# Two states of a selective scan moved from the scan loop into the feed-forward block ahead of it

## The chip, the cores and the metric

The kernel runs on one core of a Trainium2 chip. The metric is the time of one execution on the device, in microseconds. Before the change the median of three executions is 419.0 us (418.51 to 420.48).

## What is computed

For two batches of 1024 tokens by 128 channels, all in float32:

```python
x = x + mamba(layernorm(x))
x = x + ffn(layernorm(x))
x = x + attention(layernorm(x))      # softmax over the query axis
x = x + ffn(layernorm(x))            # the same weights again
```

The part that the change touches is the selective scan inside `mamba`, with 256 inner channels `e` and 16 states `n`:

```python
dA  = exp(delta[t, e] * A[e, n])                       # decay
h   = dA * h + (delta[t, e] * u[t, e]) * B[t, n]       # drive: du * B
y_e = sum over n of h * C[t, n]; y = (y + u * D) * silu(z); out = y @ W_out
```

The feed-forward block is `hidden = x @ W1 + b1`, then `relu(hidden + coef * sin(...))`, then `@ W2 + b2`.

## The kernel before

**Tiling.** The 256 inner channels lie on 128 partitions in two halves (`h`), time along the free axis. The sequence of a batch is cut into two chunks of 512, so that there are four chunks, `q` = 0 to 3; chunks 0 and 1 are batch 0, chunks 2 and 3 batch 1. One chunk is 16 states of two halves, 32 scans.

**One state** passes five engines. ScalarE's `decays` (L726) writes exp(delta * a) into a PSUM bank. TensorE's `b_row` (L1460) copies the row of B of that state to all partitions of the one bank `BB` by a selecting matmul; for that B is kept as three bfloat16 parts in `b3` (high, middle, low), which steps `b3_high`, `b3_rest`, `b3_mid`, `b3_sub`, `b3_low` make on ScalarE and TensorE. VectorE's `drive` (L1026) multiplies that bank by `du` = delta * u into one of four slots of `dbu`; for the second half of states 3, 5, ... 15 GpSimd makes the drive instead, from rows of B that a DMA has broadcast (L542). VectorE's `scan` (L1043) reads decays and drive and writes one of four slots of `hs`. GpSimd's `products` (L536) multiplies `hs` by the row of C (broadcast by DMA into `c_all`), and TensorE's `y_sum` (L1466) adds the product into the bank of y, `YY` + half, by an identity matmul. The slots tie them: a scan waits for the product of two states before, a product for the sum of two states before.

**Order.** Each engine has its program written out by hand. After chunks 0 and 1, whose work beside the scan stands in the table `BESIDE` (one entry for each state), the feed-forward block of batch 0 follows (`ffn((0, 1), aside)`): eight units in turns; turn `n` starts unit `n` and finishes unit `n - 1`. In a unit TensorE multiplies (L1519), ScalarE makes turns (L748) and whole turns (L753), VectorE their difference (L1102), ScalarE the sine (L757), VectorE the product with the coefficient (L1110) and the relu (L1116), TensorE the second product (L1537); each four units end in an addition on VectorE (L1122). `aside(n, j)` puts other work between: on VectorE the gate of chunk 1 (L1068) in turn 1, the addition of the projected y (L1083) and moments (L924, L928, L909) in turn 2, the normalisation of half 1 in turn 3, and at (9, 0) `first_drive(NCH)`, the drive of state 0 of chunk 2. Units 4 to 7 need half 1 normalised and turned. The banks of the block's second products are those of y, so that y's sums for chunk 2 wait until both halves are read (`out_read`, 2).

**The loop after it** has m = 0 to 31 for the states of chunks 2 and 3. In state m VectorE makes the drive of the next state, then the scans of this one. Beside it runs the attention of batch 0, one key tile at a time: scores on TensorE at the states in `KEY`, row maximum one state later (L1148), softmax on ScalarE and transposes two later, the product with the values three or more later. The loop's first states also hold key and value matmuls (`k_folded`, `values`) and `half_turn`. `state` keeps the last column of each scan of chunk 2 for chunk 3 (L731).

```python
KEY = (4, 7, 10, 14, 17, 21, 24, 27)
POOL_STATES = tuple(range(NPT - 1, NST, 2))
...
g.tensor_tensor(prod[:, sl, :], hs[:, sl, :], c_row, ALU.mult)                      # L536
v_.tensor_tensor_scan(hs[:, sl, :], ps[:, DA + h, :], dbu[:, sl, :], initial, ...)  # L1043
```

GpSimd's program between the loops is `root(ROOTS_FIRST + 1)` (an inverse root for half 1), `normalise(2)` and `normalise(3)` (L497 to L509). SyncE issues the loads of C and B for each chunk in order (L443 to L456).

Of the kernel before, what the change touches and what calls it, by code (L numbers as in the profile page):

```python
# [56 lines left out]
def convolved(k, h):  # L57
# [35 lines left out]
    [("b3_rest", 2)],  # L93
    [("b3_mid", 2), ("b3_sub", 2), ("z", 2, 0), ("z", 2, 1), ("b3_high", 3)],
    [("b3_low", 2)] + outs("z", 2) + [("z", 3, 0), ("du", 2)],
    [("z", 3, 1), ("half_turn", 0)],
    outs("z", 3) + [("half_turned", 0), ("b3_rest", 3)],
    [("b3_mid", 3), ("b3_sub", 3)],
    [("b3_low", 3)],
# [12 lines left out]
KEY = (4, 7, 10, 14, 17, 21, 24, 27)  # L112
# [53 lines left out]
def build(nc, hidden, norm_w, w_in, conv_w, w_x, w_dt, b_dt, a_log, d_param, w_out,  # L166
          w_q, w_k, w_v, w1, b1, phases, q_real, q_imag, w2, b2, out):
    with ExitStack() as ctx:
# [89 lines left out]
        pT = delta[:, :, :, :].rearrange("p b h (i d) -> p b h i d", d=P)  # L258
        vt = ebuf[:, :].rearrange("p (i d) -> p i d", d=D)
# [54 lines left out]
        dA_ready = sem("dA_ready")  # L314
        B_ready = sem("B_ready")
# [63 lines left out]

        def b3_full(k):  # L380

            return xdb[:, cols(k)]
# [28 lines left out]
        def _(sp):  # L411
# [24 lines left out]
            for q in range(BATCH * NCH):  # L436
# [5 lines left out]
                sp.wait_ge(c_stored, 32 * (q + 1))  # L442
                for g in range(NST // 2):  # L443
# [21 lines left out]
        def _(pool):  # L465
# [134 lines left out]
        def _(act):  # L600
# [35 lines left out]
            def step(name, k, *args):  # L636
# [12 lines left out]
                elif name == "half_turned":  # L649
                    half_turned(k)  # L650
                elif name in ("x_out", "z_out"):
# [67 lines left out]
            def decays(q, i, r):  # L719
# [3 lines left out]
                for h in range(EH):  # L723
                    if not (q == 0 and is0(i) and r == 0):
                        act.wait_ge(h_ready, k + (h - 1))
                    s.activation(ps[:, DA + h, :], delta[:, b, h, c * CH:(c + 1) * CH], ACT.Exp,  # L726
                                 scale=a_sb[:, h, bass.ds(i * NPT + r, 1)]).then_inc(dA_ready, 1)
                    if c == 0 and not (is0(i) and r == 0):

                        sl = (2 * r + h - 2) % SLOTS  # L730
                        s.copy(state[:, bass.ds(i * (2 * NPT) + (2 * r + h - 2), 1)], hs[:, sl, CH - 1:CH])  # L731

# [82 lines left out]
            def aside(n):  # L815
# [10 lines left out]
            for m in range(2 * NST):  # L826
                q, n = NCH + m // NST, m % NST
                if n == 0:
# [4 lines left out]
                if m == 0:  # L833
                    half_turned(2)
                elif m == 1:
                    kv_copy(0, 0, 0)
                    kv_copy(0, 0, 1)
                elif m == 2:
                    half_turned(3)
                elif m == 3:  # L840
                    kv_copy(0, 1, 0)
                elif m == 4:
# [57 lines left out]
        def _(dve):  # L900
# [128 lines left out]
            def scan(q, i, r):  # L1029
# [3 lines left out]
                for h in range(EH):  # L1033
# [5 lines left out]
                    dve.wait_ge(dA_ready, k + (h + 1))  # L1039
# [3 lines left out]
                    v_.tensor_tensor_scan(hs[:, sl, :], ps[:, DA + h, :], dbu[:, sl, :], initial, ALU.mult, ALU.add)\  # L1043
# [200 lines left out]
            def aside(n, j):  # L1244
# [14 lines left out]
            for m in range(2 * NST):  # L1259
# [485 lines left out]
```

## Time and profile before

| what | value |
|---|---|
| median of three executions | 419.0 us |
| the profiled execution, in all | 419.18 us |
| its span, first to last instruction | 417.4 us |
| VectorE busy | 355.2 us |
| mean granted TensorE clock | 0.98 |
| chunk 1's last scan begins | 149.09 us |
| feed-forward block of batch 0, on VectorE | 152.5 to 185.9 us |
| loop over chunks 2 and 3, on VectorE | 185.9 to 306 us |

All stretches of time are counted from the span's start. Engines in the rows: PE is TensorE, DVE VectorE, ACT ScalarE, POOL GpSimd, SPq the queue of SyncE's transfers. A timeline row gives the start, the time from the first start to the last end, the engine, the line and the operation, output and inputs with their shapes, and how many such instructions it merges (x2); in brackets stands the idle time of the engine ahead of it and what ended it. Instructions of one engine overlap a little, so that a row's length is slightly over the distance to the next.

### The profile page before, as it was taken

What the parts mean: (1) busy time and instruction counts of PE and PEld (TensorE: products, weight loads), DVE (VectorE), ACT (ScalarE), POOL (GpSimd) and SP (SyncE); (2) the same over time, 40 slices, a digit from 0 to 9 for tenths busy, and PEclk for the clock granted to TensorE, in tenths of its full rate; (3) what the DMA queues carried; (4) which work ended last, traced back from release to release, by engine and by line L of the source; (5) the groups of instructions that cost most, each with busy time, mean ns of one, the idle gap of its engine ahead of it and who ended that gap; (6) DMA issues with size and microseconds to landing.
All of it is one profiled execution on the core that took longest, in us unless ns stands there. A gap on an engine that the chain in (4) does not pass through costs nothing. (4 is left out here: it accounts for less than half of the span.)

```text
span 417.4 us, 4870 instructions
## 1 busy us (share of the span) xinstructions
PE 358.4 (86%) x1402; PEld 206.9 (50%) x1402; DVE 355.2 (85%) x619; ACT 257.4 (62%) x456; POOL 244.5 (59%) x243
## 2 busy tenths in 40 slices
PE   1949979989998896858899979989898987999984
PEld 1314434433532344553455545645566765677863
DVE  5898898979899968689999999999988997555675
ACT  2466799657677667546666645446585785544672
POOL 6227988877699971049999848979951410003000
PEclk9969999999999999789999999999999999999999
DMA  6444343449033236001221272000000000000001
GB/s 170 119 151 146 132 153 107 152 139 184 8 127 115 66 113 166 6 0 49 75 79 50 103 156 70 3 0 0 2 0 1 27 0 2 26 1 2 2 0 50
DMA packets 19770, 28.68 MB, mean 69 GB/s; under 512 B 2400, under 2 KB 7328, under 8 KB 19744
## 3 DMA queue, kind: packets, MB, share of 16 engines
q1 hardware_dynamic: 19744, 28.38, 23.4%
q8 instruction: 11, 0.18, 0.2%
q14 instruction: 15, 0.12, 0.1%
HBM read 27.06 MB, written 1.31 MB: 68 GB/s over the span
## 5 line engine op out<-in xcount | busy, mean ns | idle before, releaser
L536 POOL TENSOR_TENSOR prod<-hs,c_all 128x512 f32<-128x512 f32 x128 | 161.4, 1285 | 37.9 <-DVE hs L1043 27.3
L1466 PE MATMUL ps<-prod,ident 128*128 128x512 f32 x256 | 122.9, 598 | 4.1 <-POOL prod L536 2.7
L726 ACT ACTIVATE ps<-delta,a_sb 128x512 f32<-128x512 f32 x128 | 87.7, 690 | 57.3 <-DVE hs L1043 56.6
L1043 DVE TENSOR_TENSOR_SCAN hs<-ps,state,dbu 128x512 f32<-128x512 f32 x64 | 78.3, 1266 | 4.5 <-issue 2.4
L497 POOL TENSOR_TENSOR rstd<-var_eps,minus_half 128x4 f32<-128x4 f32 (+1 forms) x15 | 17.1, 1143 | 110.4 <-DVE var_eps L909 102.4
L1043 DVE TENSOR_TENSOR_SCAN hs<-ps,dbu 128x512 f32<-128x512 f32 x64 | 74.4, 1205 | 4.7 <-ACT ps L726 4.5
L1466 PEld LDWEIGHTS ps<-prod,ident 128*128 128x128 f32 x256 | 47.1, 190 | 54.2 <-issue 32.9
L1026 DVE TENSOR_TENSOR dbu<-ps,du 128x512 f32<-128x512 f32 x100 | 64.7, 677 | 4.9 <-PE ps L1460 2.9
L1537 PE MATMUL ps<-w_sb,u 128*128 128x128 f32 x256 | 37.0, 290 | 10.5 <-DVE u L1116 10.3
L1460 PE MATMUL ps<-b,bsel 128*128 128x512 bf16 x64 | 24.8, 387 | 24.4 <-DVE dbu L1026 22.8
L1537 PEld LDWEIGHTS ps<-w_sb,u 128*128 128x128 f32 x256 | 33.9, 201 | 21.8 <-DVE u L1116 18.0
L1519 PE MATMUL ps<-xnT,w_sb 128*128 128x512 f32 x64 | 37.7, 686 | 3.3 <-DVE u L1110 1.7
L542 POOL TENSOR_TENSOR dbu<-b_rows,du 128x512 f32<-128x512 f32 x28 | 35.5, 1270 | 0.0
L1584 PEld LDWEIGHTS ps<-ebuf,delta 128*128 128x128 f32 x256 | 30.8, 192 | 8.0 <-issue 7.4
L1110 DVE SCALAR_TENSOR_TENSOR u<-delta,coef,ps 128x512 f32<-128x512 f32 x32 | 23.9, 746 | 10.5 <-ACT delta L757 10.0
L1584 PE MATMUL ps<-ebuf,delta 128*128 128x128 f32 x256 | 31.5, 276 | 0.3 <-issue 0.3
L757 ACT ACTIVATE delta<-s2buf 128x512 f32<-128x512 f32 x32 | 20.1, 630 | 18.0 <-DVE s2buf L1102 17.9
L780 ACT ACTIVATE zs<-ps,negm 128x1024 f32<-128x1024 f32 x16 | 17.8, 1116 | 21.1 <-DVE negm L1148 21.1
L1565 PE MATMUL ps<-xnT,du 128*128 128x512 f32 x64 | 30.0, 592 | 0.0
L1102 DVE SCALAR_TENSOR_TENSOR s2buf<-s2buf,sbuf_ 128x512 f32<-128x512 f32 x32 | 23.8, 743 | 6.6 <-ACT s2buf L753 6.6
L1422 PE MATMUL ps<-xnT,wconv 128*128 128x512 f32 x56 | 27.9, 625 | 0.0
L1460 PEld LDWEIGHTS ps<-b,bsel 128*128 128x128 bf16 x64 | 6.3, 98 | 41.7 <-DVE dbu L1026 35.4
(145 smaller groups left out, 475.1 us busy)
## 6 DMA issues: line engine op xcount, KB each, us to landing
c_all<-bc_scratch SPq DMA_DIRECT2D x32, 512.0 KB, 3.7
b_rows<-bc_scratch SPq DMA_DIRECT2D x4, 1280.0 KB, 12.9
b_rows<-bc_scratch SPq DMA_DIRECT2D x4, 512.0 KB, 5.5
out_dram<-x_tok SPq DMA_DIRECT2D x4, 256.0 KB, 2.3
x_tok<-ttn_a_hidden_states_dram SPq DMA_DIRECT2D x2, 256.0 KB, 2.9
hs<-in_L_attn_a_conv_w_dram SPq DMA_DIRECT2D x1, 512.0 KB, 4.4
x_tok<-ttn_a_hidden_states_dram SPq DMA_DIRECT2D x1, 512.0 KB, 4.2
w_sb<-in_L_ffn_W_dram SPq DMA_DIRECT2D x2, 256.0 KB, 3.9
```

The source lines that it names most:

```text
L536: g.tensor_tensor(prod[:, sl, :], hs[:, sl, :], c_row, ALU.mult).then_inc(prod_ready, 1)
L542: g.tensor_tensor(dbu[:, SLOTS - 1, :], b_rows[:, row, :], du[:, b, 1, c * CH:(c + 1) * CH], ALU.mult)\
L726: s.activation(ps[:, DA + h, :], delta[:, b, h, c * CH:(c + 1) * CH], ACT.Exp, scale=a_sb[:, h, bass.ds(i * NPT + r, 1)]).then_inc(dA_read ...
L1026: v_.tensor_tensor(dbu[:, (2 * r + h) % SLOTS, :], ps[:, BB, :], du[:, b, h, c * CH:(c + 1) * CH], ALU.mult)\
L1043: v_.tensor_tensor_scan(hs[:, sl, :], ps[:, DA + h, :], dbu[:, sl, :], initial, ALU.mult, ALU.add)\
L1422: ins = mm(ps[:, bank, :], wconv_v[:, tap, h, :], xnT[:, b, tap + c * CH:tap + (c + 1) * CH], start=(tap == 0), stop=(tap == KCONV - 1))
L1460: mm(ps[:, BB, :], flat(bsel[:, bass.ds(i * NPT + r, 1), :]), b3[:, b, c * CH:(c + 1) * CH], start=True, stop=True).then_inc(B_ready, 1)
L1466: mm(ps[:, YY + h, :], ident[:, :], prod[:, (2 * r + h) % SLOTS, :], start=is0(i) and r == 0, stop=True, skip_group_check=True).then_inc(y ...
L1519: mm(ps[:, UP[(U - first) % 3], :], w1_v[:, U % FC, :], xT_of(b)[:, cols(h)], start=True, stop=True).then_inc(hid_in_psum, 1)
L1537: ins = mm(ps[:, SUM[g_ % 2], i * D:(i + 1) * D], act_sb[:, U % SLOTS, i * P:(i + 1) * P], w2_sb[:, f, :], start=False, stop=(f == FC - 1) ...
L1565: ins = mm(ps[:, bank + t, :], kt, xT_of(b)[:, t * CH:(t + 1) * CH], start=True, stop=True)
L1584: ins = mm(ps[:, bank, 0:D], pT[:, J // TILES, par, i, :], vt[:, i, :], start=(i == 0), stop=(i == TILES - 1))
```

## The change

The first two states of chunk 2 are worked inside the feed-forward block. ScalarE computes their four decays during chunk 1 (`early`, 0 and 1) into SBUF: those of state 0 into the part of `du`, those of state 1 into the part of `zs` that chunk 0 no longer needs. A DMA broadcasts the two rows of B into `ebuf`, and GpSimd makes all four drives behind its last product of chunk 1. VectorE scans state 0 at (4, 1) and state 1 at (9, 0), there behind the drive of state 2 in place of state 0's. GpSimd's products of the two states stand ahead of `normalise(2)` and `normalise(3)`. The loops start at m = 2; TensorE adds state 0's products and fills the bank for state 3's drive between block and loop. The steps `b3_mid`, `b3_sub`, `b3_low` of chunk 3 move later, the last two into the block. `KEY` is set anew, and the side work of m = 0 to 4 goes to m = 2 to 6.

```diff
-    [("b3_rest", 2)],
+    [("b3_rest", 2), ("early", 0)],
...
-    [("z", 3, 1), ("half_turn", 0)],
+    [("z", 3, 1), ("half_turn", 0), ("early", 1)],
     outs("z", 3) + [("half_turned", 0), ("b3_rest", 3)],
-    [("b3_mid", 3), ("b3_sub", 3)],
-    [("b3_low", 3)],
+    [],
+    [("b3_mid", 3)],
...
-KEY = (4, 7, 10, 14, 17, 21, 24, 27)
+KEY = (6, 9, 12, 15, 18, 21, 24, 27)
+EARLY = 2
...
+        early_rows = ebuf[:, :].rearrange("p (r t) -> p r t", t=CH)
...
+        def is_early(q, i, r):
+            return q == NCH and is0(i) and r < EARLY
+
+        def decay_of(q, i, r, h):
+            if is_early(q, i, r):
+                return (du, zs)[r][:, 0, h, 0:CH]
+            return ps[:, DA + h, :]
...
+                if q == NCH:
+                    src = bc_dram[b, 0:EARLY, c * CH:(c + 1) * CH].partition_broadcast(P)
+                    sp.dma_start(early_rows[:, :, :], src).then_inc(early_loaded, 16)
...
+            pool.wait_ge(early_loaded, 16)
+            pool.wait_ge(du_ready, NCH + 1)
+            pool.wait_ge(h_ready, STEPS * NCH)
+            for r in range(EARLY):
+                for h in range(EH):
+                    g.tensor_tensor(dbu[:, 2 * r + h, :], early_rows[:, r, :], du[:, 1, h, 0:CH], ALU.mult).then_inc(dbu_ready, 1)
             root(ROOTS_FIRST + 1)
+            products(NCH, 0, 0)
             normalise(2)
+            products(NCH, 0, 1)
             normalise(3)
-            for m in range(2 * NST):
+            for m in range(EARLY, 2 * NST):
...
+            def early_decays(r):
+                act.wait_ge(side_copied, DONE["dt1", NCH])
+                if r == 0:
+                    act.wait_ge(dbu_ready, STEPS)
+                    act.wait_ge(pool_dbu_ready, len(POOL_STATES))
+                else:
+                    act.wait_ge(y2_ready, EH)
+                for h in range(EH):
+                    s.activation(decay_of(NCH, 0, r, h), delta[:, 1, h, 0:CH], ACT.Exp, scale=a_sb[:, h, r:r + 1]).then_inc(early_decay, 1)
...
+                elif n == 2:
+                    step("b3_low", NCH + 1)
                 elif n == 4:
                     half_turned(1)
             ffn((0, 1), aside)
             exp_tables()
             act.wait_ge(q_ready, 2 * FC)
-            for m in range(2 * NST):
+            first_states()
+            for m in range(EARLY, 2 * NST):
...
-                    dve.wait_ge(dA_ready, k + (h + 1))
+                    if is_early(q, i, r):
+                        dve.wait_ge(early_decay, 2 * r + h + 1)
+                    else:
+                        dve.wait_ge(dA_ready, k + (h + 1))
...
+                elif (n, j) == (4, 1):
+                    scan(NCH, 0, 0)
                 elif (n, j) == (9, 0):
-                    first_drive(NCH)
+                    drive(NCH, 0, EARLY)
+                    scan(NCH, 0, 1)
             ffn((0, 1), aside)
             half_norm(3)
-            for m in range(2 * NST):
+            for m in range(EARLY, 2 * NST):
...
                 if (n, j) == (0, 0):
                     y_sum(NCH - 1, NST // NPT - 1, NPT - 1)
+                    step("b3_sub", NCH + 1)
...
-                    b_row(NCH, 0, 0)
+                    b_row(NCH, 0, EARLY)
             ffn((0, 1), aside, EH * NCH, (2, 3))
             half_turn(2)
+            pe.wait_ge(out_read, 2)
+            pe.wait_ge(y2_ready, EH * NCH)
+            y_sum(NCH, 0, 0)
+            b_row(NCH, 0, EARLY + 1)
-            for m in range(2 * NST):
+            for m in range(EARLY, 2 * NST):
```

## Rows read from the trace of the kernel before

**Rows 1.** Busy table of the page: busy us (share of the span) and instructions

```profile
PE 358.4 (86%) x1402; PEld 206.9 (50%) x1402; DVE 355.2 (85%) x619; ACT 257.4 (62%) x456; POOL 244.5 (59%) x243
```

**Rows 2.** Stretches of the span (stretch, length, busy of each engine, clock, DMA share, GB/s)

```profile
146.00:182.00 36.00, 29.38 (x112) 18.86 (x111) 25.91 (x54) 23.64 (x34) 13.49 (x15) 0.86 0.29 83
...
192.80:243.00 50.20, 47.71 (x177) 25.01 (x175) 49.17 (x59) 32.64 (x75) 47.19 (x38) 1.00 0.25 82
...
262.00:305.00 43.00, 39.25 (x170) 23.34 (x169) 42.63 (x67) 22.35 (x36) 39.03 (x41) 1.00 0.00 1
```

**Rows 3.** Timeline of VectorE, 182 to 244: start, us, instruction, idle time before

```profile
182.54 1.29 DVE L1026 TENSOR_TENSOR dbu<-ps,du 128x512 f32<-128x512 f32 x2 [0.72 <-PE ps L1460]
183.75 0.68 DVE L1122 TENSOR_TENSOR x_tok<-ps,x_tok 128x512 f32<-128x512 f32 x1
...
185.93 1.29 DVE L1026 TENSOR_TENSOR dbu<-ps,du 128x512 f32<-128x512 f32 x2
187.14 2.33 DVE L1043 TENSOR_TENSOR_SCAN hs<-ps,dbu 128x512 f32<-128x512 f32 x2
189.38 1.26 DVE L1026 TENSOR_TENSOR dbu<-ps,du 128x512 f32<-128x512 f32 x2
190.56 2.33 DVE L1043 TENSOR_TENSOR_SCAN hs<-ps,dbu 128x512 f32<-128x512 f32 x2
192.81 0.67 DVE L1026 TENSOR_TENSOR dbu<-ps,du 128x512 f32<-128x512 f32 x1
...
243.02 1.29 DVE L1026 TENSOR_TENSOR dbu<-ps,du 128x512 f32<-128x512 f32 x2 [0.94 <-PE ps L1460]
```

**Rows 4.** Timeline of VectorE inside the feed-forward block of batch 0

```profile
152.52 2.16 DVE L1102 SCALAR_TENSOR_TENSOR s2buf<-s2buf,sbuf_ 128x512 f32<-128x512 f32 x1 [0.97 <-ACT s2buf L753]
...
156.16 0.49 DVE L1116 TENSOR_SCALAR u<-u,b_sb 128x512 f32<-128x512 f32 x1
156.56 1.28 DVE L1068 TENSOR_TENSOR y<-ps,zs 128x512 f32<-128x512 f32 x2
...
170.91 0.69 DVE L1102 SCALAR_TENSOR_TENSOR s2buf<-s2buf,sbuf_ 128x512 f32<-128x512 f32 x1 [3.00 <-ACT s2buf L753]
```

**Rows 5.** Timeline of GpSimd, 149 to 220

```profile
149.19 4.95 POOL L536 TENSOR_TENSOR prod<-hs,c_all 128x512 f32<-128x512 f32 x4
162.35 1.38 POOL L497 TENSOR_TENSOR rstd<-var_eps,minus_half 128x4 f32<-128x4 f32 x1 [8.22 <-DVE var_eps L909]
...
186.10 1.01 POOL L497 TENSOR_TENSOR rstd<-var_eps,minus_half 128x4 f32<-128x4 f32 x1 [5.26 <-DVE var_eps L909]
...
189.49 4.96 POOL L536 TENSOR_TENSOR prod<-hs,c_all 128x512 f32<-128x512 f32 x4
...
219.41 2.49 POOL L536 TENSOR_TENSOR prod<-hs,c_all 128x512 f32<-128x512 f32 x2 [0.42 <-DVE hs L1043]
```

**Rows 6.** Timeline of VectorE, three operations beside GpSimd's products

```profile
124.39 1.52 DVE L1083 TENSOR_TENSOR x_tok<-y,x_tok 128x512 f32<-128x512 f32 x1
...
295.04 0.84 DVE L909 TENSOR_SCALAR var_eps<-mv 128x4 f32<-128x4 f32 x1
...
306.35 1.09 DVE L1102 SCALAR_TENSOR_TENSOR s2buf<-s2buf,sbuf_ 128x512 f32<-128x512 f32 x1
```

**Rows 7.** The instructions of line 1102: durations in ns, lowest, median, highest

```profile
L1102 DVE SCALAR_TENSOR_TENSOR s2buf<-s2buf,sbuf_ x32: 658/684/2159, 152.5 to 410.0; 128x512 f32<-128x512 f32 x32
```

**Rows 8.** Timeline of TensorE, the sums of chunk 1's last state

```profile
154.40 1.88 PE L1466 MATMUL ps<-prod,ident 128*128 128x512 f32 x4
```

**Rows 9.** Timeline of ScalarE, decays of chunk 1

```profile
129.86 0.69 ACT L726 ACTIVATE ps<-delta,a_sb 128x512 f32<-128x512 f32 x1 [1.09 <-DVE hs L1043]
...
139.56 0.69 ACT L726 ACTIVATE ps<-delta,a_sb 128x512 f32<-128x512 f32 x1 [0.91 <-DVE hs L1043]
```

**Rows 10.** Timeline of VectorE, the scans of chunk 1's last state

```profile
149.09 2.46 DVE L1043 TENSOR_TENSOR_SCAN hs<-ps,state,dbu 128x512 f32<-128x512 f32 x2 [1.90 <-ACT ps L726]
```

**Rows 11.** DMA issues of the page: engine, count, KB each, median us to landing

```profile
c_all<-bc_scratch SPq DMA_DIRECT2D x32, 512.0 KB, 3.7
```

More of the change, by code:

```diff
@@ L314, in build @@
         dA_ready = sem("dA_ready")
+        early_decay = sem("early_decay")
+        early_loaded = sem("early_loaded")
         B_ready = sem("B_ready")
@@ L650, in step @@
                     half_turned(k)
+                elif name == "early":
+                    early_decays(k)
                 elif name in ("x_out", "z_out"):
@@ L726, in decays @@
                     s.activation(ps[:, DA + h, :], delta[:, b, h, c * CH:(c + 1) * CH], ACT.Exp,
-                                 scale=a_sb[:, h, bass.ds(i * NPT + r, 1)]).then_inc(dA_ready, 1)
+                                 scale=a_sb[:, h, bass.ds(i * NPT + r, 1)])\
+                        .then_inc(dA_ready, EARLY * EH + 1 if (q, i, r, h) == (NCH, 0, EARLY, 0) else 1)
                     if c == 0 and not (is0(i) and r == 0):
@@ L731, in decays, with first_states @@
                         s.copy(state[:, bass.ds(i * (2 * NPT) + (2 * r + h - 2), 1)], hs[:, sl, CH - 1:CH])
+            def early_decays(r):
[7 more added lines that the diff above has]
+                    s.activation(decay_of(NCH, 0, r, h), delta[:, 1, h, 0:CH], ACT.Exp, scale=a_sb[:, h, r:r + 1]).then_inc(early_decay, 1)
+            def first_states():
+                act.wait_ge(h_ready, STEPS * NCH + EH)
+                for h in range(EH):
+                    s.copy(state[:, h:h + 1], hs[:, h, CH - 1:CH])
             def last_states(q):
@@ L825, in _ @@
             act.wait_ge(q_ready, 2 * FC)
-            for m in range(2 * NST):
+            first_states()
+            for m in range(EARLY, 2 * NST):
                 q, n = NCH + m // NST, m % NST
-                if n == 0:
+                if m in (EARLY, NST):
                     act.wait_ge(du_ready, q + 1)
@@ L832, in _ @@
                     last_states(q - 1)
-                if m == 0:
+                if m == 2:
                     half_turned(2)
-                elif m == 1:
+                elif m == 3:
                     kv_copy(0, 0, 0)
                     kv_copy(0, 0, 1)
-                elif m == 2:
+                elif m == 4:
                     half_turned(3)
-                elif m == 3:
+                elif m == 5:
                     kv_copy(0, 1, 0)
-                elif m == 4:
+                elif m == 6:
                     kv_copy(0, 1, 1)
@@ L1042, in scan @@
                     initial = 0.0 if c == 0 else state[:, bass.ds(i * (2 * NPT) + (2 * r + h), 1)]
-                    v_.tensor_tensor_scan(hs[:, sl, :], ps[:, DA + h, :], dbu[:, sl, :], initial, ALU.mult, ALU.add)\
+                    v_.tensor_tensor_scan(hs[:, sl, :], decay_of(q, i, r, h), dbu[:, sl, :], initial, ALU.mult, ALU.add)\
                         .then_inc(h_ready, 1)
@@ L1460, in b_row @@
                 mm(ps[:, BB, :], flat(bsel[:, bass.ds(i * NPT + r, 1), :]), b3[:, b, c * CH:(c + 1) * CH],
-                   start=True, stop=True).then_inc(B_ready, 1)
+                   start=True, stop=True).then_inc(B_ready, EARLY + 1 if (q, i, r) == (NCH, 0, EARLY) else 1)
             def y_sum(q, i, r):
@@ L1630, in _ @@
                     half_turn(5)
-                if m == 1:
-                    pe.wait_ge(out_read, 2)
                 scan_state(q, n // NPT, n % NPT)
-                if m == 0:
+                if m == 2:
                     k_folded(0, 0)
                     values(0, 0)
-                elif m == 1:
+                elif m == 3:
                     half_turn(3)
-                elif m == 2:
+                elif m == 4:
                     k_folded(0, 1)
-                elif m == 3:
+                elif m == 5:
                     values(0, 1)
```

## The prediction

> **What bounds the kernel now.** I began with the busy table: VectorE stands at 85% of the span and GpSimd at 59% [rows 1]. That mean mixes stages, so the table of stretches came next [rows 2]. In the feed-forward block of batch 0 (146 to 182) VectorE works 25.91 of 36 us and waits for the rest. From 192.8 to 243, the scan of chunk 2, it works 49.17 of 50.2, TensorE 47.71, GpSimd 47.19: all three are nearly full, and VectorE is the fullest. From 262 to 305 VectorE has 42.63 of 43. The timeline of VectorE shows it without a gap from 182.54 through 192.81 [rows 3]; the first wait after that, 0.94 us, is at 243.02. So a microsecond taken from VectorE between 183 and 305 reaches the end, as long as TensorE and GpSimd follow; one that is put into a hole of the feed-forward block is free. The hole that matters is the 3.00 us of idle time ahead of 170.91 [rows 4]. The clock there is low (0.86 over the stretch, against 1.00 in the scan [rows 2]).
>
> **What leaves the loop.** States 0 and 1 of chunk 2 begin at 185.93 (two drives, two scans) and 189.38 (the same); the drive of state 3 follows at 192.81 [rows 3]. In the new order the loop begins with that drive, since states 0 and 1 are done and state 2's drive takes the place of the first one at 182.54. That is 192.81 - 185.93 = 6.88 us less: 4 scans and 4 drives. Two row-selecting matmuls of TensorE (L1460) go as well; all the sums of products stay.
>
> **What comes back in the block.** One state of scans takes 189.38 - 187.14 = 2.24 us. State 0 is scanned in turn 4, between the last relu of the first four units and the unit that waits for the turned half: in the 3.00 us hole. Cost 0, and 2.24 if the hole closes. State 1 is scanned at turn 9 behind the drive, ahead of the last addition (183.75): nothing hides it, +2.24. Both scans now read their decays from SBUF and not from PSUM. No row has such a scan; drives with one PSUM input and plain products of two SBUF inputs cost about the same here, and I keep 2.24.
>
> **TensorE's first row.** Behind the block TensorE waits for both outputs to be read, then adds the products of state 0 and only then fills the bank for state 3's drive. The last addition starts at 183.75 + 2.24 = 185.99 and ends near 186.67. A state's sums take 1.88 for four matmuls [rows 8]; with one more, put at 0.4 from these four, the bank is full at about 188.9. VectorE comes to the drive at 185.93 + 2.24 = 188.17. So a new wait of +0.7 (0.3 to 1.2). Up to here: -6.88 + 2.24 + 0.7 = -3.9.
>
> **GpSimd's four drives.** They run right after the last product of chunk 1, which ends at 149.19 + 4.95 = 154.14 [rows 5], and take 4 x 1.24 = 5.0 us, to 159.1 and a bit over. GpSimd was idle there (8.22 us before its root at 162.35), so for its own queue they cost nothing: the root of half 1 is still due later. Their rows of B come by one more broadcast load of the size of one of C's, 3.7 us [rows 11], issued with chunk 2's stores long before. But VectorE has them beside it. At 152.52 its two-SBUF-input operation took 2.16 us, where the median of its line is 0.68 [rows 7], and ended some 0.5 us after GpSimd's last product (154.14) did [rows 4, 5]: held to 154.0, then run. The same is seen at 124.39 (1.52 us), at 306.35 (1.09) and with a tensor_scalar on 4 columns at 295.04 (0.84) [rows 6]. In three of these the hold fits the rest of the GpSimd instruction then running (at most 1.24); the one at 152.52 let an end near 152.9 pass. In the new block the relu of unit 0 (156.16) and unit 1's operation behind the gate fall among the four drives. VectorE's held operation ends near 154.65, drives then start every 1.24, the relu wants 156.16 and gets 157.1: +0.9. It stands directly ahead of the gate (156.56), and gate, projection, addition and normalisation are the chain to the 3.00 us hole, so that all of it moves. Bounds: 0 (the relu falls between) and 2.9 (let in at 159.1, after all four).
>
> The Trainium skill, "SBUF — State Buffer", section "Who interferes with whom", says that VectorE with two SBUF inputs, or in a two-port mode, and a GpSimd operation that reads SBUF share one port pair as an exclusive lock, kept by the first for its whole instruction. By that rule, which three of the four rows fit and the one at 152.52 exceeds, the hold ends with one drive and the sum keeps +0.9. The rule speaks against this change, since drives and early scans alike now have two SBUF inputs.
>
> **State 0's products.** They are ready for GpSimd from 169 on, but state 0's second scan follows the first without a gap, so I take them to start as it ends, near 170.1. Then the first product runs to 171.3 and unit 4's operation, wanted at 170.91 [rows 4], waits: +0.4 (0 to 1.6, a second product included). State 1's products run from 186.0; behind them come state 3's pool drive and the normalisation, whose variance on VectorE may be held (0.84 at 295.04), under the +0.7 already counted; without that cover it costs 0.7 or so.
>
> **GpSimd and TensorE in the loop.** Before, GpSimd is busy without a pause from 186.10, or 189.49, to 219.41 [rows 5]. In the new order it does products and drive of state 1 (3 x 1.24 = 3.7, from 186.0 to 189.7, both shifted by the same +1.3) and then the normalisation (189.49 - 186.10 = 3.4): state 2's product starts at 194.4 against 195.6 (189.49 + 5 x 1.24), only 1.2 earlier, while VectorE is 2.6 earlier. VectorE had over a microsecond in hand there; by my count of slots some 0.2 to 0.3 us is left at states 8 and 9. For TensorE the key tiles now come every three states. Its own work from 192.8 to 243 was 1.46 us under VectorE's (47.71 against 49.17 [rows 2]), and three tiles and a fourth's scores lie in chunk 2 as before, with the third tile's values moved past its end, as one row maximum of VectorE is. I take +0.4 for both (0 to 2).
>
> **Edits at nothing.** Four early decays on ScalarE, 0.69 each: the first pair falls in the hole of 1.09 before 129.86, the second in 0.91 before 139.56 [rows 9], and their successors are not yet wanted; without those holes 1.4 each. The cast of B's middle part now stands behind state 15's decays, so the wait of 1.90 at 149.09 [rows 10] goes; yet GpSimd is the later one there (no pause from 149.19 to 154.14), and the gate waits for its last product, by way of sums that end at 154.40 + 1.88 [rows 8]. Gain 0, up to 0.3. The low part's cast stands ahead of unit 2's turns; unit 1's sine waits longer for VectorE anyway. Two state copies lie in ScalarE's idle time.
>
> **Sum.** -3.9 + 0.9 + 0.4 + 0.4 = -2.2. The profiled execution took 419.18 in all, 0.2 above the median of 419.0; I put the difference on the median: **416.8**.
>
> **Rivals.**
> A, this sum: 416.8, own range 415.7 to 417.9. Chance 0.40.
> B, light contention: VectorE's operations fall between GpSimd's, and only the loop's terms are left, -3.9 + 0.4 = -3.5: 415.5. For it: the median of the line shows no hold at all [rows 7]. Against: the drives leave no gaps. Chance 0.20.
> C, GpSimd or TensorE becomes the bound in chunk 2: GpSimd is only 1.2 earlier, and the closer key tiles load TensorE; the gain in the loop is cut to the lesser figure, about -0.6 with a small wait: 418.4. Against: from 262 to 305 both had about 4 us to spare [rows 2]. Chance 0.19.
> D, the slower side: VectorE is locked out of the port until GpSimd has run dry, as the row at 152.52 did past one instruction's end. Price: 2.9 at the relu, 1.6 at unit 4, and 0.8 at the variance before state 3's drive, 5.3 - 3.9 = +1.4: 420.4. It decides from the point where holds sum to over 3.9; the waits of C on top (up to 2) give 422. Chance 0.16.
> E, the change gives nothing, since the hole of 3.00 has another bound behind it (the state 0 scan costs 2.24 after all, with A's terms): about 419.0. Chance 0.05.
>
> **How the numbers follow.** About 0.5% (2.1 us) is what a measurement of this kernel can tell from no change; faster means under 416.9, slower over 421.1. A lies on the border and I give it two thirds to faster, as B is whole: 0.27 + 0.20 = 0.47. D gives 0.12 of its 0.16 to slower, once the waits of C join. The rest, 0.41, is within. The range goes from -4.3 (the first-row wait at 0.3 and no other cost) to D's sum: 414.7 to 420.4.
>
> **What would show it.** Right: two scans in the former hole before unit 4 and that hole down to under 1 us; no drives ahead of two of the four scans; the drive of state 3 at about 190.2; a relu or unit-1 operation of VectorE stretched beside GpSimd's drives near 156; no wait of VectorE over 0.5 us in chunk 2 but the first-row one. Wrong: such operations stretched by several us (D); waits for L1466, L1460 or for products between 195 and 243 that sum to over 1 us (C); no stretched operation (B); a wait as long as before ahead of unit 4, on top of the scans (E). I am also wrong if waits of 1 us or more come up after 262.

## The result, and the profile after

The changed kernel takes **425.31 us** (median of 4 executions, 424.12 to 425.95), the kernel before beside it 419.74 (4 executions, 418.51 to 421.16): a ratio of 1.0117, 95% interval 1.009 to 1.0145. It is slower by 5.6 us (3.8 to 6.1). The prediction said 416.8 and, at its worst, 420.4.

The profiled execution took 425.32 in all (span 423.5, mean granted clock 0.963). Executions of one and the same kernel differ here in how chunk 0 comes through, and by some 2 us from there on. In the first profile of before, chunk 1's last scan begins at 149.09, in another execution of that kernel (below, 421.26 us, span 419.5, clock 0.972) at 151.53. The changed kernel's profile has the later start, so I compare it with that second execution.

VectorE in the changed kernel's timeline, from chunk 1's last scan to the drive of state 3 (`remote`: the profile names no releaser):

```profile
151.43 1.28 DVE L1094 TENSOR_TENSOR_SCAN hs<-ps,state,dbu 128x512 f32<-128x512 f32 x1 [0.89 <-POOL dbu L559]
154.06 7.69 DVE L1153 SCALAR_TENSOR_TENSOR s2buf<-s2buf,sbuf_ 128x512 f32<-128x512 f32 x1 [1.34 <-ACT s2buf L798]
162.44 0.75 DVE L1161 SCALAR_TENSOR_TENSOR u<-delta,coef,ps 128x512 f32<-128x512 f32 x1 [0.70 <-ACT delta L802]
...
163.63 1.28 DVE L1119 TENSOR_TENSOR y<-ps,zs 128x512 f32<-128x512 f32 x2
...
166.55 0.75 DVE L1161 SCALAR_TENSOR_TENSOR u<-delta,coef,ps 128x512 f32<-128x512 f32 x1 [1.05 <-ACT delta L802]
...
175.62 2.33 DVE L1094 TENSOR_TENSOR_SCAN hs<-du,dbu 128x512 f32<-128x512 f32 x2
178.60 0.97 DVE L1153 SCALAR_TENSOR_TENSOR s2buf<-s2buf,sbuf_ 128x512 f32<-128x512 f32 x1 [0.65 <-ACT s2buf L798]
...
190.89 1.29 DVE L1074 TENSOR_TENSOR dbu<-ps,du 128x512 f32<-128x512 f32 x2 [1.03 <-remote]
...
196.43 0.32 DVE L957 TENSOR_SCALAR var_eps<-mv 128x4 f32<-128x4 f32 x1
197.35 0.69 DVE L1074 TENSOR_TENSOR dbu<-ps,du 128x512 f32<-128x512 f32 x1 [0.61 <-PE ps L1514]
```

GpSimd in the same execution:

```profile
151.34 4.97 POOL L553 TENSOR_TENSOR prod<-hs,c_all 128x512 f32<-128x512 f32 x4
156.24 4.95 POOL L602 TENSOR_TENSOR dbu<-ebuf,du 128x512 f32<-128x512 f32 x4
...
176.97 3.73 POOL L553 TENSOR_TENSOR prod<-hs,c_all 128x512 f32<-128x512 f32 x2 [5.43 <-issue]
...
193.39 3.33 POOL L553 TENSOR_TENSOR prod<-hs,c_all 128x512 f32<-128x512 f32 x2 [4.51 <-DVE hs L1094]
196.67 1.28 POOL L559 TENSOR_TENSOR dbu<-b_rows,du 128x512 f32<-128x512 f32 x1
```

The row to see is L1153 at 154.06. The line's median is 0.68 us, as before [rows 7]; this one, the first operation of the block, took 7.69. It counts as busy, so no wait shows it, and the busy table hides it in a sum. It ended at 161.75, 0.56 after GpSimd's last early drive (156.24 + 4.95 = 161.19), just as the operation of 2.16 in [rows 4] ended behind the last product. VectorE was held through two products and all four new drives.

VectorE in the execution of before with the later start:

```profile
151.53 2.46 DVE L1043 TENSOR_TENSOR_SCAN hs<-ps,state,dbu 128x512 f32<-128x512 f32 x2 [1.91 <-ACT ps L726]
154.96 2.15 DVE L1102 SCALAR_TENSOR_TENSOR s2buf<-s2buf,sbuf_ 128x512 f32<-128x512 f32 x1 [0.97 <-ACT s2buf L753]
157.81 0.75 DVE L1110 SCALAR_TENSOR_TENSOR u<-delta,coef,ps 128x512 f32<-128x512 f32 x1 [0.70 <-ACT delta L757]
...
184.68 1.29 DVE L1026 TENSOR_TENSOR dbu<-ps,du 128x512 f32<-128x512 f32 x2 [0.63 <-PE ps L1460]
...
194.94 0.66 DVE L1026 TENSOR_TENSOR dbu<-ps,du 128x512 f32<-128x512 f32 x1
```

Four marks in the two timelines give the account, each the difference of two starts:

| mark | before | after | later by | of it new |
|---|---|---|---|---|
| unit 0's product with the coefficient | 157.81 | 162.44 | 4.63 | +4.63, the hold |
| the drive at (9, 0) | 184.68 | 190.89 | 6.21 | +1.58, the rest of the block |
| the drive of state 3 | 194.94 | 197.35 | 2.41 | -3.80, the four scans and drives that left the loop |
| first operation behind chunk 3 | 308.46 | 312.22 | 3.76 | +1.35, waits in the loop |

Leaving the loop gave back 3.80 of the 3.9 that were forecast. The block gave away 6.21, and the change comes out at +3.8 by these marks and +4.0 by the spans.

Two things are to be seen in the stretch of the 1.58. TensorE, with the relu late, first idles and then runs at a lower clock. Timeline of TensorE, after:

```profile
158.40 0.39 PE L1457 MATMUL ps<-b,minus_ident 64*128 64x512 bf16 x1
163.24 2.10 PE L1573 MATMUL ps<-xnT,w_sb 128*128 128x512 f32 x2 [4.45 <-DVE u L1161]
165.13 2.62 PE L1563 MATMUL ps<-wout_sb,y 128*128 128x128 f32 x16
```

Windows of the same profile (stretch, length, busy of PE, PEld, DVE, ACT, POOL, granted clock, DMA share, GB/s):

```profile
158.80:163.20 4.40, 0.00 (x0) 0.00 (x0) 3.69 (x2) 1.42 (x2) 2.40 (x2) 0.99 0.81 180
163.20:168.00 4.80, 4.76 (x21) 3.54 (x22) 3.16 (x6) 4.72 (x8) 0.00 (x0) 0.65 0.77 198
168.00:175.00 7.00, 3.01 (x20) 2.24 (x20) 6.30 (x20) 3.85 (x6) 1.38 (x1) 0.88 0.04 11
175.00:180.00 5.00, 4.98 (x11) 2.95 (x12) 3.89 (x5) 2.49 (x4) 3.03 (x2) 0.50 0.00 0
```

The second execution of before, same columns:

```profile
163.00:170.00 7.00, 3.00 (x18) 2.25 (x17) 6.26 (x21) 3.98 (x6) 1.38 (x1) 0.78 0.59 152
170.00:175.00 5.00, 5.00 (x14) 2.82 (x15) 1.21 (x3) 2.84 (x5) 0.00 (x0) 0.63 0.05 13
```

In the changed kernel the granted clock is at full speed (2.4 GHz) while TensorE stands idle, and averages 0.65 right behind, where it is full of work: most of that stretch goes at the lower level (1.2 GHz), as does the whole of 175 to 180. Two matmuls of L1573 take 2.10 and not 1.25 as in the second execution of before. That one has a stretch at the lower level in this block too (0.78 over 163 to 170, 0.63 over 170 to 175), where its unit 4 begins. The second thing is ScalarE: the cast that `b3_low` of chunk 3 puts into turn 2 stands ahead of unit 1's sine, and VectorE waits 1.05 for that where it waited 0.70.

### The profile page after: what moved, and what is told of

It reads as the page before. It is cut to its first block and busy times, and to the rows that moved or that the text cites. A ratio compares the mean times of both kernels' runs of the same rounds, so it can differ in the third digit from the quotient of the medians.

```text
span 423.5 us, 4855 instructions
## 1 busy us (share of the span) xinstructions
PE 361.3 (85%) x1387; PEld 209.0 (49%) x1400; DVE 359.6 (85%) x615; ACT 256.5 (61%) x456; POOL 251.2 (59%) x247
## 5 line engine op out<-in xcount | busy, mean ns | idle before, releaser
L553 POOL TENSOR_TENSOR prod<-hs,c_all 128x512 f32<-128x512 f32 x128 | 163.5, 1303 | 50.4 <-DVE hs L1094 35.2
L1520 PE MATMUL ps<-prod,ident 128*128 128x512 f32 x256 | 125.8, 609 | 10.2 <-POOL prod L553 3.6
L753 ACT ACTIVATE ps<-delta,a_sb 128x512 f32<-128x512 f32 x124 | 85.0, 690 | 53.7 <-DVE hs L1094 52.3
L1094 DVE TENSOR_TENSOR_SCAN hs<-ps,dbu 128x512 f32<-128x512 f32 x60 | 69.8, 1204 | 5.4 <-ACT ps L753 4.7
L1074 DVE TENSOR_TENSOR dbu<-ps,du 128x512 f32<-128x512 f32 x96 | 62.1, 675 | 7.4 <-PE ps L1514 4.5
L1591 PE MATMUL ps<-w_sb,u 128*128 128x128 f32 x256 | 38.0, 296 | 11.4 <-DVE u L1167 11.0
L1591 PEld LDWEIGHTS ps<-w_sb,u 128*128 128x128 f32 x256 | 34.8, 205 | 22.6 <-DVE u L1167 18.7
L1573 PE MATMUL ps<-xnT,w_sb 128*128 128x512 f32 x64 | 38.3, 696 | 7.8 <-DVE u L1161 6.2
L1514 PE MATMUL ps<-b,bsel 128*128 128x512 bf16 x49 | 19.6, 400 | 16.4 <-DVE dbu L1074 15.0
L1153 DVE SCALAR_TENSOR_TENSOR s2buf<-s2buf,sbuf_ 128x512 f32<-128x512 f32 x32 | 29.5, 923 | 4.6 <-ACT s2buf L798 4.6
L793 ACT ACTIVATE sbuf_<-ps,b_turns 128x512 f32<-128x512 f32 x32 | 21.8, 680 | 9.6 <-PE ps L1573 9.5
```

The costliest lines, as they stand in the source:

```text
L1074: v_.tensor_tensor(dbu[:, (2 * r + h) % SLOTS, :], ps[:, BB, :], du[:, b, h, c * CH:(c + 1) * CH], ALU.mult)\
L1094: v_.tensor_tensor_scan(hs[:, sl, :], decay_of(q, i, r, h), dbu[:, sl, :], initial, ALU.mult, ALU.add)\
L1153: v_.scalar_tensor_tensor(part[:, sl, :], whole[:, sl, :], ROUND, turn[:, sl, :], ALU.subtract, ALU.subtract)\
L1520: mm(ps[:, YY + h, :], ident[:, :], prod[:, (2 * r + h) % SLOTS, :], start=is0(i) and r == 0, stop=True, skip_group_check=True).then_inc(y ...
L1573: mm(ps[:, UP[(U - first) % 3], :], w1_v[:, U % FC, :], xT_of(b)[:, cols(h)], start=True, stop=True).then_inc(hid_in_psum, 1)
L1591: ins = mm(ps[:, SUM[g_ % 2], i * D:(i + 1) * D], act_sb[:, U % SLOTS, i * P:(i + 1) * P], w2_sb[:, f, :], start=False, stop=(f == FC - 1) ...
```

## The experiments

**Theory Q** stands in the expectations. It is about the port that the prediction names under GpSimd's four drives. By the theory, VectorE's operation with two SBUF inputs can enter only where GpSimd's next instruction still has something to wait for when the running one begins; instructions whose waits are all met ahead follow each other with the port in hand. Against it stood that the hold lasts as long as GpSimd has work at all, or that the time was lost elsewhere.

### The four drives with waits between them

Each waits for the end of the instruction ahead of it, the first for the last product.

```diff
             pool.wait_ge(h_ready, STEPS * NCH)
+            pool.wait_ge(prod_ready, STEPS * NCH)
             for r in range(EARLY):
                 for h in range(EH):
+                    if r or h:
+                        pool.wait_ge(dbu_ready, STEPS * NCH + 2 * r + h)
```

> The changed kernel, but GpSimd starts its first early drive only when its last product is complete, and each further drive only when the one before it is complete. Same work, same engine, same place. Theory Q (VectorE gets the shared port only when GpSimd's next instruction still waits for something at the moment when the running one begins; with all waits met ahead, GpSimd passes the port from one instruction to the next): VectorE's first operation of the block, 7.69 us in the changed kernel, gets in behind the last product and takes 2.5 to 3 us; later operations beside the drives are held for at most one drive, 1.24 us each. The kernel takes 421.5 to 423, 3 to 4 us less than the changed one. Rival P (GpSimd wins the port by priority as long as it has work): still 7 us or more, and no gain. Rival N (the 7.69 us are something else): no change either.

416.94 us (10 executions), before 419.22 (24), ratio 0.9969 [0.994, 0.9998]. VectorE:

```profile
154.26 2.80 DVE L1156 SCALAR_TENSOR_TENSOR s2buf<-s2buf,sbuf_ 128x512 f32<-128x512 f32 x1 [1.34 <-ACT s2buf L801]
...
158.54 1.28 DVE L1170 TENSOR_SCALAR u<-u,b_sb 128x512 f32<-128x512 f32 x1
```

GpSimd:

```profile
151.54 4.97 POOL L553 TENSOR_TENSOR prod<-hs,c_all 128x512 f32<-128x512 f32 x4
156.68 6.07 POOL L605 TENSOR_TENSOR dbu<-ebuf,du 128x512 f32<-128x512 f32 x4 [0.17 <-POOL prod L553]
```

The four drives still run, even longer (6.07 with the gaps), and the hold falls from 7.69 to 2.80: to the gap at 156.5 and no further. The relu then loses 0.8 beside a drive (1.28 for 0.49): that is the +0.9 of the prediction, where it was expected. Not the drives' work but their chain without a gap held VectorE.

The median gains more than expected (421.5 to 423). The profiled execution itself took 421.10, with a wait of 1.72 at the drive of state 3, so that this trace serves for the hold and not for the median.

### The four drives behind the block's own steps

They wait for ScalarE's and VectorE's parts of units 0 and 1, so that each starts when VectorE has passed.

```diff
                 for h in range(EH):
+                    pool.wait_ge(*((part_ready, 1), (act_ready, 1), (part_ready, 2), (part_ready, 2))[2 * r + h])
```

> The changed kernel, with each early drive of GpSimd put behind a step of VectorE, so that it falls where VectorE works with one SBUF input or waits: the first behind unit 0's difference, the second behind unit 0's relu, the third and fourth behind unit 1's difference. If the hold of 7.69 us is the whole loss of the block, that operation takes 2.2 to 3 us, nothing else in turns 1 and 2 is over 1.2 us, and the kernel gains about 4.9 us on the changed one: 420 to 421, equal to the kernel before within 0.5%, or better by up to 1.5. If the loss lies elsewhere (TensorE's clock, ScalarE's new work), it stays above 423.

417.65 us (10), ratio 0.9959 [0.9941, 0.9978]. VectorE:

```profile
154.22 2.80 DVE L1154 SCALAR_TENSOR_TENSOR s2buf<-s2buf,sbuf_ 128x512 f32<-128x512 f32 x1 [1.34 <-ACT s2buf L799]
157.72 0.75 DVE L1162 SCALAR_TENSOR_TENSOR u<-delta,coef,ps 128x512 f32<-128x512 f32 x1 [0.70 <-ACT delta L803]
158.51 0.49 DVE L1168 TENSOR_SCALAR u<-u,b_sb 128x512 f32<-128x512 f32 x1
...
160.11 0.80 DVE L1154 SCALAR_TENSOR_TENSOR s2buf<-s2buf,sbuf_ 128x512 f32<-128x512 f32 x1
...
184.04 1.28 DVE L1075 TENSOR_TENSOR dbu<-ps,du 128x512 f32<-128x512 f32 x2
```

With the hold of the drives gone (the one of the products, 2.80, stays) the change is a small gain, where it was a loss of 1.2%. The expectation, 420 to 421, counted the hold alone. The trace shows what came on top: against the changed kernel, unit 0's product with the coefficient is 4.72 earlier and the drive at (9, 0) 6.85 (184.04 for 190.89). So more than the hold goes with it. Waits in the loop were nearly those of the changed kernel: 0.29, 0.52, 1.43, and 0.61 at the drive of state 3. This kernel and the one with waits between the drives cannot be told apart in time: their intervals overlap.

### The kernel before with four products more

The cost alone: before, with four GpSimd operations of two SBUF inputs, results unused, behind its last product.

```diff
+            pool.wait_ge(h_ready, STEPS * NCH)
+            for j in range(SLOTS):
+                g.tensor_tensor(dbu[:, j, :], delta[:, 1, j % EH, 0:CH], u[:, 1, j % EH, 0:CH], ALU.mult).then_inc(extra_made, 1)
             root(ROOTS_FIRST + 1)
...
                 elif (n, j) == (9, 0):
+                    dve.wait_ge(extra_made, SLOTS)
                     first_drive(NCH)
```

> The kernel before, with nothing of the change but four GpSimd products of two SBUF operands, 128x512 each, behind its last product of chunk 1, into the drive slots, which the kernel overwrites later (the results are not used). If the hold alone makes the loss: VectorE's first operation of the block takes 7 to 7.7 us and the kernel 4.5 to 5.5 us more than before, 424 to 425. If the loss needs the rest of the change (early scans, decays in SBUF, the moved steps), less than 2 us more than before.

427.96 us (4), ratio 1.0191 [1.0159, 1.0222]. VectorE:

```profile
151.55 2.46 DVE L1047 TENSOR_TENSOR_SCAN hs<-ps,state,dbu 128x512 f32<-128x512 f32 x2 [1.89 <-ACT ps L730]
154.98 7.04 DVE L1106 SCALAR_TENSOR_TENSOR s2buf<-s2buf,sbuf_ 128x512 f32<-128x512 f32 x1 [0.97 <-ACT s2buf L757]
162.71 0.75 DVE L1114 SCALAR_TENSOR_TENSOR u<-delta,coef,ps 128x512 f32<-128x512 f32 x1 [0.70 <-ACT delta L761]
...
191.42 1.29 DVE L1030 TENSOR_TENSOR dbu<-ps,du 128x512 f32<-128x512 f32 x2 [1.20 <-PE ps L1465]
```

The start is that of the second execution of before to 0.02 us. The hold adds 4.90 (162.71 - 157.81), and by the drive at (9, 0) it is 6.74 (191.42 - 184.68): 1.84 more in the rest of the block, with nothing of the change in it. The clock goes as in the changed kernel, 0.64 over 163.2 to 168 and 0.50 over 175 to 180. The time lay above the expected 424 to 425, mostly by this after-effect. Against before, this kernel loses 8.7 us and the changed kernel 5.6: all the rest of the change is worth some 3 us.

### A gap for the operation that was held before too

If Q holds, the 2.16 us of [rows 4] go as well, with one wait between the last two products of chunk 1 in the kernel before.

```diff
+                    if (q, i * NPT + r, h) == (NCH - 1, NST - 1, 1):
+                        pool.wait_ge(prod_ready, STEPS * NCH - 1)
```

> The kernel before with one wait more: GpSimd starts its last product of chunk 1 only when the one ahead of it is complete. Theory Q (the port changes hands only where GpSimd's next instruction still waits for something when the running one begins): VectorE's first operation of the block gets in between the two, and its 2.16 us become 0.7 to 1.2; GpSimd's last product ends 0.6 to 0.8 later. The total moves by less than 0.8 us either way, since the gate needs that product. Rival P (priority of GpSimd while it has work): 2.1 us or more as before.

VectorE, and below it GpSimd:

```profile
151.58 2.46 DVE L1045 TENSOR_TENSOR_SCAN hs<-ps,state,dbu 128x512 f32<-128x512 f32 x2 [1.90 <-ACT ps L728]
155.01 0.93 DVE L1104 SCALAR_TENSOR_TENSOR s2buf<-s2buf,sbuf_ 128x512 f32<-128x512 f32 x1 [0.97 <-ACT s2buf L755]
156.96 0.75 DVE L1112 SCALAR_TENSOR_TENSOR u<-delta,coef,ps 128x512 f32<-128x512 f32 x1 [1.01 <-ACT delta L759]
...
158.82 1.29 DVE L1070 TENSOR_TENSOR y<-ps,zs 128x512 f32<-128x512 f32 x2 [0.59 <-PE ps L1468]
```

```profile
151.65 3.75 POOL L538 TENSOR_TENSOR prod<-hs,c_all 128x512 f32<-128x512 f32 x3
155.57 1.51 POOL L538 TENSOR_TENSOR prod<-hs,c_all 128x512 f32<-128x512 f32 x1 [0.17 <-POOL prod L538]
```

One wait, already met 0.17 us after it is reached, and the operation takes 0.93 and not 2.15. Now the last product is the held one (1.51 for 1.24). The time stays: 419.41 us (12), ratio 0.9996 [0.9974, 1.0018]. The 1.2 us saved turn into 0.31 more ahead of unit 0's product with the coefficient and 0.59 ahead of the gate, which waits for sums of products that now end later. In the second execution of before those sums end at 158.73 and the gate begins at 159.00, so that the hold there cost some 0.3 us at the most.

Two places in other traces bear on Q as well. The first is 124.39 in [rows 6], in the first profile of before; VectorE, and below it GpSimd:

```profile
122.02 2.45 DVE L1043 TENSOR_TENSOR_SCAN hs<-ps,state,dbu 128x512 f32<-128x512 f32 x2
```

```profile
124.09 2.95 POOL L536 TENSOR_TENSOR prod<-hs,c_all 128x512 f32<-128x512 f32 x2
```

The first product began at 124.09, and the second one's scan ended only at 122.02 + 2.45 = 124.47. VectorE got in between the two, which took 2.95 together and not 2.50, and GpSimd had no idle time there. That fits Q, and not the simpler rule that VectorE needs a gap. The second place goes against Q: in the changed kernel the variance at 196.43 ended at 196.75, as the running product did (193.39 + 3.33 = 196.72), although GpSimd's next instruction, the drive at 196.67, had all its waits met before that product began (its rows of B, issued at 154.16, take 5.5 us to land). It is a tensor_scalar on 4 columns, and no run tells why it got in. So Q is shown for operations of 128x512 with two SBUF inputs, and not as a rule for all.

### TensorE kept busy during the hold

The changed kernel with four matmuls, results unused, in TensorE's idle stretch. The hold stays; what goes is the idle time ahead of the lower clock.

```diff
                     step("b3_sub", NCH + 1)
+                    bank = side_bank(("out", 1), 0)
+                    for _ in range(4):
+                        mm(ps[:, bank, :], w1_v[:, 0, :], xT_of(0)[:, cols(0)], start=True, stop=True)
```

> The changed kernel as it is, hold of 7.69 us included, with four more matmuls of 128x512 on TensorE behind its last step ahead of unit 3's, into a bank that the projection overwrites (their results are not used); TensorE was idle for 4.45 us there. Theory C: TensorE came out of that idle time at the lower clock level, and its slower matmuls in turns 1 to 3 and at the block's end cost 1.58 us on top of the hold. Then the first matmul of unit 3 takes 1.25 us again (2.10 in the changed kernel), the projection 2.05 (2.62), and the kernel gains 0.5 to 1.5. Rival: the 1.58 us are the moved casts of B on ScalarE and TensorE; no gain.

424.46 us (10, 421.25 to 428.63), ratio 1.0087 [1.0057, 1.0117] against before. VectorE:

```profile
153.72 7.70 DVE L1153 SCALAR_TENSOR_TENSOR s2buf<-s2buf,sbuf_ 128x512 f32<-128x512 f32 x1 [1.34 <-ACT s2buf L798]
162.11 0.75 DVE L1161 SCALAR_TENSOR_TENSOR u<-delta,coef,ps 128x512 f32<-128x512 f32 x1 [0.70 <-ACT delta L802]
...
166.23 0.75 DVE L1161 SCALAR_TENSOR_TENSOR u<-delta,coef,ps 128x512 f32<-128x512 f32 x1 [1.05 <-ACT delta L802]
...
189.54 1.29 DVE L1074 TENSOR_TENSOR dbu<-ps,du 128x512 f32<-128x512 f32 x2 [1.03 <-remote]
```

Windows (columns as above):

```profile
163.20:168.00 4.80, 4.12 (x27) 3.18 (x27) 3.71 (x8) 4.72 (x7) 0.00 (x0) 1.00 0.67 180
168.00:175.00 7.00, 2.77 (x14) 2.24 (x15) 6.30 (x20) 3.52 (x6) 1.38 (x1) 1.00 0.04 9
175.00:180.00 5.00, 3.89 (x21) 2.87 (x19) 4.30 (x5) 3.36 (x6) 3.72 (x2) 1.00 0.00 0
```

The clock stays at 1.00 through 180, and from unit 0's product with the coefficient to the drive at (9, 0) it is 27.43 us, where the changed kernel took 28.45 and the one before 26.87. So the clock is worth 1.0 in this block. It isn't a share of the 1.58, since before has its own stretch at the lower level (0.63 over 170 to 175), which this kernel hasn't. That the 1.58 comes of the hold is shown by the four extra products (1.84); how it divides is not. The wait at unit 1 stays at 1.05, 0.35 over before, with the cast ahead of it, but most of that is made up: the addition behind it (L1134 here) starts 4.78 after unit 0's product with the coefficient, against 4.68 in before. The gain does not last: in the profile the drive of state 3 now waits 2.12 behind sums of state 0 that take 3.49 and not 1.98 (clock 0.54 over 193.9 to 197, against 1.00 in the changed kernel), and the medians, 425.31 and 424.46, don't show it beyond the spread.

### State 3's row ahead of state 0's sums

From here on the drives are gated as in the second experiment. TensorE fills the bank for state 3's drive before it waits for the outputs to be read.

```diff
             half_turn(2)
+            b_row(NCH, 0, EARLY + 1)
             pe.wait_ge(out_read, 2)
...
             y_sum(NCH, 0, 0)
-            b_row(NCH, 0, EARLY + 1)
```

> The gated kernel, and TensorE fills the bank for state 3's drive before it waits for the outputs to be read and adds state 0's products. Expected: the wait of 0.61 us ahead of that drive is gone and the kernel gains 0.6 on the gated one. Rival: the products' sums come later and another wait of the same size follows within the next states, no gain.

417.39 us (9), ratio 0.9945 [0.9926, 0.9965]. The wait of 0.61 at the drive of state 3 is gone, but the first row maximum waits 0.74 and not 0.29, and a scan 0.17 for a product: most of it comes back, and the 0.26 between the medians is less than the runs resolve. The rival of the expectation holds, as far as the trace goes.

### The scores of one key tile put behind a row

The longest wait of the loop stands at the seam of chunks 2 and 3. There the scores of a key tile ran ahead of the row that VectorE's drive waits for; now they run behind it.

```diff
                     b_row(q, 0, 1)
+                    if q > NCH:
+                        pe.wait_ge(pT_high, KEY.index(NST - 1))
+                        scores(kT(0)[:, KEY.index(NST - 1) * P:(KEY.index(NST - 1) + 1) * P], 0, SIDE)
...
-                if J is not None:
+                if J is not None and m != NST - 1:
```

> The gated kernel with TensorE's row first, and the scores of the key tile of state 15 put behind the first selecting matmul of chunk 3, which VectorE's drive of state 1 of chunk 3 waited 1.43 us for. Expected: that wait falls to 0.5 us or less and the kernel gains about 1.0 on the kernel with the row first (median near 416.4). Rival: VectorE waits for those scores at its next row maximum instead, and nothing is gained.

416.65 us (6), before 419.54 (17), ratio 0.9918 [0.9893, 0.9943]; the lowest median of all, though its interval overlaps those of its neighbours. The seam in the timeline of VectorE, this kernel:

```profile
238.25 1.26 DVE L1075 TENSOR_TENSOR dbu<-ps,du 128x512 f32<-128x512 f32 x2
240.00 1.29 DVE L1075 TENSOR_TENSOR dbu<-ps,du 128x512 f32<-128x512 f32 x2 [0.48 <-PE ps L1515]
```

The wait fell from 1.43 to 0.48, so that 0.95 of it came from the scores that the new `KEY` had put on that state.

### Both, and the gap between the products

The gap of the kernel before, put into the last kernel:

```diff
+                    if (q, i * NPT + r, h) == (NCH - 1, NST - 1, 1):
+                        pool.wait_ge(prod_ready, STEPS * NCH - 1)
```

> The kernel with the scores behind the row, and in addition the wait ahead of GpSimd's last product of chunk 1. By theory Q VectorE's first operation of the block takes 1.2 to 1.7 us in place of 2.8, unit 0's relu lies ahead of the gate's data, and the kernel gains 0.3 to 0.6 on the one with the scores behind the row; at worst 0 when the later product cancels it. Median 415.8 to 416.4.

416.89 us (6), ratio 0.9929 [0.9902, 0.9957]. The first operation takes 1.57 and not 2.80, and nothing comes of it, where 0.3 to 0.6 was expected: the relu takes 1.18 beside a drive, and the gate waits 0.23. Like before with a gap, the saved time has TensorE's sums behind it.

### One state moved instead of two

Only state 0, which goes into the hole. State 1's scan at (9, 0) is not hidden, so that its move saves only the two drives that GpSimd makes.

```diff
-KEY = (6, 9, 12, 15, 18, 21, 24, 27)
-EARLY = 2
+KEY = (5, 8, 11, 14, 17, 21, 24, 27)
+EARLY = 1
```

Side work of the loop's first states moves one state forward with it. Beside it, on the same chip, ran the kernel with two states and state 3's row first, once more.

> The gated kernel with the row first, with only state 0 worked early: two drives of GpSimd, two scans in the hole ahead of unit 4; state 1 goes back to the loop, whose side work and first key tiles stand one state earlier (5, 8, 11, 14, 17, 21, 24, 27). By the sum, state 1 in the block gives 3.43 in the loop for 2.24 in the block, 1.2 net, so that one state alone is 1.2 slower than two: about 418.4. Rival L: with two states TensorE and GpSimd give part of it back in the loop (waits of 0.74, 0.52 and 1.43 us), with one state those are smaller; then both come out within 0.5 us of each other.

> The gated kernel with the row first once more, on the same chip as the one-state kernel and beside it: 417.0 to 417.8.

One state 417.18 us (9), ratio 0.9934 [0.991, 0.9958]; two states 418.13 (12), ratio 0.9947 [0.9924, 0.9971]. Both came out other than expected (418.4 for one state, 417.0 to 417.8 for two), and the intervals overlap: the second state adds nothing that can be measured. Both keep a wait of 1.35 or 1.43 at the seam. Which of the loop's smaller waits eat the second state's drives was not taken apart.

### The kernel before once more

> The kernel before, unchanged, for a second profile of it. In the first one VectorE's scan of state 14 of chunk 1 begins at 144.75 us, in the changed kernel at 146.92 and in the gated ones near 146.97, though no instruction differs before state 9 of that chunk. If this offset is chance, the second profile lies between or equals one of them (144.7 or 146.9) and its total moves with it by about 2 us; if it belongs to the change, it is 144.7 again.

421.26 us, span 419.5; chunk 1's last scan begins at 151.53, with nothing changed. The 2.4 us against the first profile thus belong to no edit. Its rows stand above.

## Why the prediction was wrong, point by point

**GpSimd's four drives** is the step that failed. The prediction priced the hold at +0.9 (0 to 2.9); measured are 4.63 at unit 0, and 1.58 behind it that had no term at all. The prediction had seen that the row at 152.52 [rows 4] outlasted a product's end, and still let VectorE in between the last product and the first drive ("held operation ends near 154.65"), as the other three rows would have it. It then looked for the hold at the relu and at unit 1, behind the place where it struck. The first drive's waits were met before the last product began (the last scan ends at 151.43 + 1.28 = 152.71), so that there was no way in at 156.3, nor behind any drive. The row at 152.52 fits this in hindsight: the two products at the end of chunk 1 had their scans done ahead. With waits between the drives the predicted +0.9 at the relu appears (1.28 for 0.49).

The Trainium skill, "SBUF — State Buffer", section "Who interferes with whom", has the pair of ports kept for the whole instruction by whoever issues first, the other engine fully blocked. By that rule the operation at 154.06 would have run at the end of the product then in work, near 155.1 by my estimate, and been done by 155.8; it was done at 161.75. With a gap behind the running product the trace agrees (0.93 us, let in as that product ended); where GpSimd's instructions follow each other without one it does not, and the measurement decides.

**Rival D** named the mechanism, "locked out of the port until GpSimd has run dry", at 0.16, and gave it 420.4: it counted 2.9 at the relu, and holds at unit 4 and the variance. By the row at 154.06 the place is unit 0's first operation, with five drives and products still to come, and the price 4.63 + 1.58. The holds at unit 4 and the variance were small, 0.29 (178.60: 0.97 for 0.68) and 0.15 (196.43: 0.32 for 0.17).

**What leaves the loop, what comes back, the first row:** together -3.9, measured -3.80. The scans of state 0 went into the hole of 3.00, of which 0.65 was left; the wait at the drive of state 3 was 0.61 for 0.7 predicted.

**State 0's products:** +0.4 predicted. VectorE lost 0.29 there. The prediction took the products to start when the second scan ends; the first began 0.2 after the second scan did, was held beside it, and the two, with VectorE's operation of unit 4 between them, took 3.73 for 2.5.

**GpSimd and TensorE in the loop:** +0.4 (0 to 2), measured 1.35: row maxima wait 0.34 and 0.54, the drive at the seam 1.44 for 0.93. The mechanism was named, "the closer key tiles load TensorE", and the size too small; rival C's GpSimd was not the bound, since no wait of VectorE over 0.15 in the changed kernel's loop is for a product.

**Edits at nothing.** The early decays cost nothing: they run as two pairs of 1.32, and no wait of VectorE for ScalarE's decays follows. The stall of 1.90 [rows 10] went without gain, as said: 0.89 for GpSimd's drive took its place. The low part's cast was wrong in a small way: "unit 1's sine waits longer for VectorE anyway", but the cast stands behind that wait's end, and unit 1 waits 0.35 longer, of which some 0.1 is left at the next addition.

**The sum.** -3.80 + 4.63 + 1.58 + 1.35 = +3.76. Between the medians it is 5.6: the executions of before mix both starts, and of the four of the changed kernel none is under 424.

## What to carry to other kernels

Before GpSimd work is put beside a VectorE operation with two SBUF inputs (or a tensor_scalar like the relu, 1.28 for 0.49 beside a drive), look at whether GpSimd's instructions have their waits met ahead: such a chain held VectorE to its end here, and one wait on the predecessor's completion (0.17 us here) opens it. The hold shows as busy time, so look for one instruction that is far over its line's median. Where a held engine feeds TensorE, count the time at the lower clock behind its idle stretch as well, and where an earlier stall was free, ask what stands behind it before a fix is credited.

## What the runs showed of the hardware

A VectorE operation of 128x512 with two SBUF inputs was held for 7.04 and 7.69 us (0.68 alone), through six GpSimd instructions that followed each other with their waits met; a wait met in 0.17 us between two of them let VectorE in.

It works the other way too: a scan of VectorE with decays and drives both in SBUF held GpSimd's product beside it (state 1's two products took 3.33 for 2.5, the first of them beside the scan), which scans with decays in PSUM don't (four products in 4.97 beside them).

A stretch of 4.45 us without a matmul was followed by one of full work at a mean granted clock of 0.65, and filling the idle stretch with matmuls made that 1.00, and the next two as well (0.88 and 0.50 became 1.00). With four extra products and 4.77 us idle it was 0.64. Idle TensorE itself was shown with a clock of 0.99.
